# Time mix without GpSimd's products and weight splits, an earlier start of its matmuls, and a clamp by spare PSUM columns

## The diff under test

The mix is computed as h_prev + mix * (h - h_prev) on VectorE alone, one chunk of 128 channels at a time. The loads of the first weights and the order on TensorE change: the first two time mix products come ahead of the keys, and two key groups ahead of the third product. The first two products of the channel mix take weights and tokens unsplit in float32; the splits of the other six blocks are on ScalarE and VectorE. ScalarE copies the first two key groups between its second and its third function of the scans, and none of the weight roundings is left there. In the attention, the score view is 2 x 362 columns wide; the second part has 360 scores and two spare columns that hold the upper limit, so that the running minimum meets it, and L1010 goes. The diff, cut to its core:

```diff
+def mix_tokens(m, dve, own, h, step, wanted, done):
+
+    own.settle()
+    own(dve.tensor_tensor(step, h[:, :, 1:], h[:, :, 0:S], ALU.subtract))
+    own.settle()
+    for to, mix in wanted:
+        for k in range(KC):
+            dve.scalar_tensor_tensor(to[:, k], step[:, k], m.col(mix, k), h[:, k, 0:S], ALU.mult, ALU.add).then_inc(m.sem(done), 1)
...
-        beside()
+        keep_warm(m, pe, 7, 12)
         for i, b in enumerate(self.blocks):
-            pe.wait_ge(m.sem("tm_mixed"), i + 1)
+            if i == 2:
+                beside()
+            pe.wait_ge(m.sem("tm_mixed"), KC * (i + 1))
             linear_channels(m, pe, b, self.a[:, i], i).then_inc(m.sem("tm_mm"), 1)
...
-    def gpsimd(self, pool):
-        m = self.m
-        pool.wait_ge(m.sem("tm_h"), 1)
-        for i in range(3):
-            pool.tensor_tensor(self.b[:, i], self.h[:, :, 0:S], spread(self.keep[:, i]), ALU.mult).then_inc(m.sem("tm_old"), 1)
...
-            ins = dve.tensor_scalar(self.h[:, k, 1:], m.ps[:, 3, k * S:(k + 1) * S], m.col("ln1_g", k), m.col("ln1_b", k),
-                                    ALU.mult, ALU.add)
-            if k < KC - 1:
-                own(ins)
-        own.settle()
-        ins.then_inc(m.sem("tm_h"), 1)
-        dve.wait_ge(m.sem("tm_h"), 1)
-        for i, n in enumerate(("mix_k", "mix_v", "mix_r")):
-            own(dve.tensor_tensor(self.a[:, i], self.h[:, :, 1:], spread(m.col(n, 0, KC)), ALU.mult))
-            own.settle()
-            dve.wait_ge(m.sem("tm_old"), i + 1)
-            dve.tensor_tensor(self.a[:, i], self.a[:, i], self.b[:, i], ALU.add).then_inc(m.sem("tm_mixed"), 1)
+            own(dve.tensor_scalar(self.h[:, k, 1:], m.ps[:, 3, k * S:(k + 1) * S], m.col("ln1_g", k), m.col("ln1_b", k),
+                                  ALU.mult, ALU.add))
+        mix_tokens(m, dve, own, self.h, self.b[:, 0], [(self.a[:, i], n) for i, n in enumerate(("mix_k", "mix_v", "mix_r"))],
+                   "tm_mixed")
...
+        self.whole = 2 if relu else 0
...
-            m.free[b] = (self.sem(f"w_low{i % PAIRS}"), i // PAIRS + 1)
+            m.free[b] = (self.sem("a_mm"), i + 1) if i < self.whole else self.split(i)
...
+    def split(self, i, what="low"):
+
+        n, at = divmod(i - self.whole, PAIRS)
+        return self.sem(f"w_{what}{at}"), n + 1
+
+    def pair(self, i):
+        return self.pairs[:, (i - self.whole) % PAIRS]
...
+        if i < self.whole:
+            return linear_tokens(self.m, pe, self.raw[i], self.plain, bank, start, stop)
+        if i == self.whole:
+            pe.wait_ge(self.m.sem(f"{self.name}_x_low"), 1)
+        pe.wait_ge(*self.split(i))
+        w = self.pair(i)
...
+class NarrowMLP(WideMLP):
+
+
+    def scalar(self, act, gate):
+        self.high(act, 2)
+        self.high(act, 3)
+        self.evac(act, 0)
+        self.high(act, 4)
+        self.evac(act, 1)
+        self.activate(act, 0)
+        gate()
+        self.evac(act, 2)
+        self.high(act, 5)
+        self.activate(act, 1)
+        self.high(act, 6)
+        self.evac(act, 3)
+        self.activate(act, 2)
+        self.high(act, 7)
+        self.activate(act, 3)
+
+    def vector(self, dve, finish, gate):
+        self.low(dve, 2)
+        self.low(dve, 3)
+        self.low(dve, 4)
+        self.split_vector(dve, 0)
+        gate()
+        self.low(dve, 5)
+        self.split_vector(dve, 1)
+        self.low(dve, 6)
+        self.split_vector(dve, 2)
+        self.low(dve, 7)
+        self.split_vector(dve, 3)
+        finish(0)
...
-            pe.wait_ge(m.sem("cm_mixed"), 2)
+            pe.wait_ge(m.sem("cm_mixed"), 2 * KC)
             linear_tokens(m, pe, self.cr, self.a[:, 2], self.GATE_BANK).then_inc(m.sem("cm_cr"), 1)
 
-        pe.wait_ge(m.sem("L0_x_low"), 1)
+        pe.wait_ge(m.sem("cm_mixed"), KC)
...
-    def gpsimd_ahead(self, pool):
-        for i in range(PAIRS - 1):
-            self.mlp.low(pool, i)
-
-    def gpsimd(self, pool):
-        m = self.m
-        pool.wait_ge(m.sem("cm_h"), 1)
-        for i in range(2):
-            pool.tensor_tensor(self.b[:, 1 + i], self.h[:, :, 0:S], spread(self.keep[:, i]), ALU.mult).then_inc(m.sem("cm_old"), 1)
-        self.mlp.low(pool, PAIRS - 1)
...
-        for i, n in enumerate(("cmix_k", "cmix_r")):
-            own(dve.tensor_tensor(self.a[:, 1 + i], self.h[:, :, 1:], spread(m.col(n, 0, KC)), ALU.mult))
-            own.settle()
-            dve.wait_ge(m.sem("cm_old"), i + 1)
-            dve.tensor_tensor(self.a[:, 1 + i], self.a[:, 1 + i], self.b[:, 1 + i], ALU.add).then_inc(m.sem("cm_mixed"), 1)
+            own(dve.tensor_scalar(self.h[:, k, 1:], m.ps[:, 3, k * S:(k + 1) * S], m.col("ln2_g", k), m.col("ln2_b", k),
+                                  ALU.mult, ALU.add))
+        mix_tokens(m, dve, own, self.h, self.b[:, 0], [(self.a[:, 1 + i], n) for i, n in enumerate(("cmix_k", "cmix_r"))],
+                   "cm_mixed")
...
+        self.width = KPARTS[0].stop if clip else KH
...
-        return self.m.ps[0:S, b:b + 2, 0:KH]
+        return self.m.ps[0:S, b:b + 2, 0:self.width]
+
+    def spare(self):
+
+        return self.m.ps[0:S, self.S_BANK + 1:self.S_BANK + 4:2, NKV - self.width:self.width]
...
-            for n in range(2):
+            for n, part in enumerate((slice(0, self.width), slice(self.width, NKV))):
                 for j in range(2):
                     rows = slice(j * P // 2, (j + 1) * P // 2)
-                    last = pe.matmul(self.scores(j)[:, n, :], self.qh[rows, p, :], self.kv.kt[rows, c, n * KH:(n + 1) * KH],
+                    last = pe.matmul(self.scores(j)[:, n, 0:part.stop - part.start], self.qh[rows, p, :], self.kv.kt[rows, c, part],
                                      start=True, stop=True)
...
-            act.wait_ge(self.sem("max"), p + 1)
+            act.wait_ge(self.sem("scores"), 2 * p + 2)
...
+            to = self.pr[:, self.slot(p, j), 0:2 * self.width].rearrange("s (n k) -> s n k", n=2)
+            dve.tensor_scalar(to, self.scores(j), least, None, op, ALU.min, accum_out=self.nmax(p, j)
...
-        def limit(p):
-
-            part = m.nmax[:, self.slot(p, 0):self.slot(p, 0) + 2, 0]
-            dve.wait_ge(self.sem("scores"), 2 * p + 2)
-            dve.tensor_scalar(part, part, CLAMP, None, ALU.min).then_inc(self.sem("max"), 1)
...
+                own(dve.memset(self.core.spare(), CLAMP))
...
+                m.load_block(sp, AT["w", "w_tk"])
+                m.load_block(sp, AT["w", "w_tv"])
                 sp.dma_start(m.ctx_t[:, :, KPARTS[0]], d["ctx"][:, :, KPARTS[0]]).then_inc(m.sem("ctx_load0"), 16)
-                first = AT["kv", "Wk"]
-                m.load_block(sp, first)
-                m.load_block(sp, AT["w", "w_tk"])
+                m.load_block(sp, AT["kv", "Wk"])
+                m.load_block(sp, AT["w", "w_tr"])
                 sp.dma_start(m.ctx_t[:, :, KPARTS[1]], d["ctx"][:, :, KPARTS[1]]).then_inc(m.sem("ctx_load1"), 16)
-                for b in range(RING):
-                    if b not in (first, AT["w", "w_tk"]):
-                        m.load_block(sp, b)
+                for b in range(AT["kv", "Wk"] + 1, RING):
+                    m.load_block(sp, b)
...
-                    if i == 0:
+                    if i == 2:
                         kv0.scalar(act, 0, 2)
-                    if i == 2:
-                        cmix.mlp.high(act, 0)
                     if i == 4:
-                        kv0.scalar(act, 2, 4)
-                        cmix.mlp.high(act, 1)
-                        kv0.scalar(act, 4, 8)
-                        cmix.mlp.high(act, 2)
-                        kv0.scalar(act, 8, 9)
+                        kv0.scalar(act, 2, 9)
...
-                tm.gpsimd(pool)
-                cmix.gpsimd_ahead(pool)
                 inverse_deviation(m, pool, 3)
-                cmix.gpsimd(pool)
```

More of the change, by code:

```diff
@@ L265, in __init__ @@
         self.h = sb("tm_h", [P, KC, S + 1])
-        self.keep = sb("tm_keep", [P, 3, KC])
         self.a, self.b = mixes
@@ L418, with __init__ @@
     A_BANK, T_BANK, Y_BANK = 0, 2, 4
-    def __init__(self, m, name, experts, pairs, bufs, relu):
-        self.m, self.name, self.experts, self.pairs, self.relu = m, name, experts, pairs, relu
+    def __init__(self, m, name, experts, pairs, bufs, relu, plain=None):
+        self.m, self.name, self.experts, self.pairs, self.relu, self.plain = m, name, experts, pairs, relu, plain
         self.n = experts * NJ
+        self.whole = 2 if relu else 0
         self.fast = list(range(self.n)) if relu else [0, self.n - 2, self.n - 1]
         self.lag = 2 if relu else 3
-        self.early, self.late = ((-1, 1), (0,)) if relu else ((), ())
         self.order = mlp_order(experts)
@@ L451, in high @@
             m.wait_block(act, self.raw[i])
-            if i >= PAIRS:
+            if i >= PAIRS + self.whole:
                 act.wait_ge(*self.used(i - PAIRS))
```

(76 more changed lines are left out.)

11 lines of the change are left out of this document (2 added, 9 removed).

## The program it belongs to

```python
h = layer_norm(x, ln1_g, ln1_b);  hp = shift(h)              # one token back
xk = h * mix_k + hp * (1 - mix_k)                            # xv, xr likewise
k, v, r = xk @ w_tk, xv @ w_tv, sigmoid(xr @ w_tr)
x = x + r * wkv(time_decay, time_first, k, v)                # scan over the tokens
h2 = layer_norm(x, ln2_g, ln2_b);  hp2 = shift(h2)
ck = h2 * cmix_k + hp2 * (1 - cmix_k)
cr = h2 * cmix_r + hp2 * (1 - cmix_r)
kk = square(relu(ck @ w_ck))                                 # 512 -> 2048
x = x + sigmoid(cr @ w_cr) * (kk @ w_cv)                     # 2048 -> 512
# cross attention, 16 heads of 32: softmax of scores limited to +-10000
q, k, v = x @ Wq + bq, ctx @ Wk + bk, ctx @ Wv + bv
x = x + softmax(clip(q @ k.T * 32 ** -0.5, -1e4, 1e4)) @ v @ Wo + bo
```

## The kernel as it stood

| | |
|---|---|
| median time | 543.18 us (542.58 to 543.78) |
| the profiled execution | 545.51 us, span of its slowest core 543.7 us |
| span of the eight cores | 524.8 to 543.7 us |
| granted clock of the eight cores | 0.924 to 0.981 |
| busy share of the span | PE 93%, DVE 64%, ACT 50%, POOL 35% |
| 11 to 27 us: PE busy, granted clock | 15.49 of 16.00 us, 1.00 |
| 27 to 50 us | 18.23 of 23.00 us, 0.85 |
| 50 to 62 us | 7.30 of 12.00 us, 0.94 |
| 62 to 76 us | 14.00 of 14.00 us, 0.83 |
| 80 to 98 us | 18.00 of 18.00 us, 0.81 |
| 98 to 142 us | 38.27 of 44.00 us, 0.74 |
| 180 to 416 us | 234.33 of 236.00 us, 0.96 |

### Its profile

One profiled execution on the slowest core, in us unless ns is written; L12 is line 12 of the kernel. 1 busy time (PEld: TensorE's weight loads), 2 busy tenths in 40 slices (PEclk: granted clock), 3 DMA queues, 4 the chain that ended last, 5 costly groups with the idle time before them and its releaser, 6 DMA issues.

```text
span 543.7 us, 7011 instructions; the slowest of 8 cores (524.8 to 543.7 us)
## 1 busy us (share of the span) xinstructions
PE 507.8 (93%) x2763; PEld 362.2 (67%) x2763; DVE 346.1 (64%) x398; ACT 272.7 (50%) x343; POOL 189.7 (35%) x92
## 2 busy tenths in 40 slices
PE   5969699988899999999999999989999999899996
PEld 3845466545668776776777777769897866765543
DVE  5598485468915888999999889874022049526302
ACT  0263363167724876787888878863243156402011
POOL 3035300003330465899998888830000000000000
PEclk9988888868788888899999999999999999899999
DMA  7994240079007797999999999997082136436000
GB/s 211 337 304 147 104 154 1 1 233 309 2 1 244 272 319 271 333 315 331 335 343 342 344 345 321 326 341 247 1 292 109 64 96 205 140 105 208 23 1 15
DMA packets 19424, 109.98 MB, mean 202 GB/s; under 512 B 2279, under 2 KB 3303, under 8 KB 7711
## 3 DMA queue, kind: packets, MB, share of 16 engines
q1 hardware_dynamic: 19392, 109.54, 60.3%
HBM read 109.33 MB, written 0.20 MB: 201 GB/s over the span
## 4 chain that ended last, share of the span: by engine, by line
PE 73%; DVE 9%; issue 6%; ACT 4%; DMA 3%; POOL 3%; SPq 1%; POOLq 0%; DVEq 0%; ACTq 0%
PE ps L471 35%; PE ps L785 7%; PE ps L788 6%; PE ps L244 4%; PE ps L253 3%; PE ps L882 3%; PE ps L231 3%; PE ps L1373 3%; PE ps L225 2%; PE ps L909 2%; PE ps L896 2%; DMA ring<-in_scales 2%; DMA ring<-in_kv 2%; DVE pr L1003 1%; DVE tm_a L690 1%
## 5 line engine op out<-in xcount | busy, mean ns | idle before, releaser
L462 DVE TENSOR_TENSOR pairs<-ring,pairs 128x2048 fp32r<-128x2048 f32 x66 | 161.9, 2455 | 29.7 <-ACT pairs L454 29.4
L454 ACT ACTIVATE pairs<-ring 128x2048 fp32r<-128x2048 f32 (+1 forms) x75 | 138.2, 1843 | 11.0 <-PE ps L471 10.8
L471 PE MATMUL ps<-pairs,xp 128*100 128x512 f32 x432 | 112.8, 414 | 4.6 <-DVE xp L620 4.6
L471 PE MATMUL ps<-pairs,hp 128*100 128x512 f32 x432 | 111.8, 411 | 1.7 <-DVE hp L560 1.5
L471 PEld LDWEIGHTS ps<-pairs,xp 128*100 128x100 f32 x432 | 75.6, 176 | 35.8 <-DVE xp L620 5.4
L471 PEld LDWEIGHTS ps<-pairs,hp 128*100 128x100 f32 x432 | 71.8, 173 | 28.4 <-DVE hp L560 2.0
L219 POOL TENSOR_TENSOR rstd<-mv,power 100x1 f32<-100x1 f32 x11 | 6.1, 551 | 227.3 <-DVE mv L211 227.3
L607 POOL TENSOR_TENSOR hp<-hg,hp 128x400 fp32r<-128x400 f32 x29 | 76.6, 2640 | 2.3
L605 POOL CAST hp<-hg 128x400 fp32r<-128x400 f32 x29 | 58.4, 2015 | 39.9 <-ACT hg L520 21.5
L462 POOL TENSOR_TENSOR pairs<-ring,pairs 128x2048 fp32r<-128x2048 f32 x6 | 27.8, 4626 | 67.0 <-ACT pairs L454 67.0
L510 ACT ACTIVATE hs<-ps 100x512 f32<-100x512 f32 x36 | 21.5, 597 | 39.0 <-PE ps L471 39.0
(11 more groups left out here) (201 smaller groups left out, 671.6 us busy)
## 6 DMA issues: line engine op xcount, KB each, us to landing
ring<-in_w SPq DMA_DIRECT2D x85, 1024.0 KB, 11.2
ring<-in_qw SPq DMA_DIRECT2D x6, 1024.0 KB, 7.6
ring<-in_scales SPq DMA_DIRECT2D x24, 256.0 KB
ring<-in_kv SPq DMA_DIRECT2D x6, 768.0 KB, 12.1
ctx_t<-in_ctx SPq DMA_DIRECT2D x1, 543.0 KB, 6.7
ctx_t<-in_ctx SPq DMA_DIRECT2D x1, 540.0 KB, 12.9
bo_row<-in_bo SPq DMA_DIRECT2D x2, 200.0 KB
lb<-in_lora_b SPq DMA_DIRECT2D x1, 396.0 KB
```

Source lines behind the costliest of these rows:

```text
L454: ins = act.activation(self.pairs[:, i % PAIRS, 0, part], m.slot(self.raw[i])[:, part], ACT.Copy)
L462: eng.tensor_tensor(self.pairs[:, i % PAIRS, 1], m.slot(self.raw[i]), self.pairs[:, i % PAIRS, 0].bitcast(F32), ALU.subtract).then_inc(sel ...
L471: last = pe.matmul(self.m.ps[0:S, bank, :], src[:, a, k, :], w[:, b, k, :], start=start and k == 0 and a == b, stop=stop and k == KC - 1 a ...
```

## Measured

Faster: a run takes 4.8% less time than it did.

| | before | after |
|---|---|---|
| median time | 543.8 us | 519.59 us |
| ratio | | 0.9523 (0.9472 to 0.9574) |
| span of the eight cores in the profile | 524.8 to 543.7 us | 511.4 to 522.2 us |
| mean granted clock of the eight cores | 0.924 to 0.981 | 0.978 to 0.995 |

The kernel became 4.8% faster, by 24.2 us. Of the kernel before one thing has to be known: in its profile four cores run at a granted clock of 0.81 from 69 to 231 us, on three other chips two to eight cores show the lower mean clock that goes with it in 13, in 5 and in 1 of 13 executions, and the slowest core sets the time.

What follows compares the result with a forecast made beforehand. TensorE was taken to set the pace up to 98 us unless VectorE and GpSimd hold it up, VectorE from 125 us. 3.2 + 4.5 - 1.1 + 5 = 11.6 us, less 1 us for clock: 543.2 - 10.6 = 532.6 us, range 525 to 541.

Steps and rivals of the forecast that it cites:

- a loss of 1 us: Granted clock, 0.74 in the attention: a denser TensorE may be granted less, so 1 us is taken off the gain.
- the idle 4.34 us of TensorE: First stretch: TensorE's wait for ScalarE's key group copies goes; less the later start, 3.2 us saved.
- a later start of 1.1 us: First stretch: TensorE starts with the first time mix product near 12.6 us instead of 11.51 us, 1.1 us later.
- not bandwidth-bound: The kernel is limited by engines, not by bandwidth: TensorE up to 98 us, VectorE from 125 us.
- the new order on TensorE: First stretch: time mix product first, keys fill the wait for the scans, ScalarE copies two groups earlier; 3.2 us saved.
- the queue and not the scans would end last: Before the turn back: VectorE's scans lose their stalls under GpSimd, but TensorE's queue ends last; no size given.
- The earlier start: Channel mix: the unrounded first two products need only the mix, not GpSimd's split; of 4.57 us waiting, 4.5 us saved.
- The loss by the unsplit products: Channel mix: each of the first two products costs 4.21 us against 7.35 / 2, about 1.1 us lost.
- The attention: Removing the clamp of two numbers a row frees 7.7 us of VectorE; TensorE follows only in part, 5 us saved.
- The later stages: The expert and later stages keep their time.

## Looking back

### Why the prediction was right in its direction and too small in its size

Main cause: the kernel's own work got some 14 to 17 us shorter, where 11.6 us had been forecast, and the clock gave about 7 us more, where a loss of 1 us had been forecast. The first part is 14.1 us of span on one core whose clock was free of the long 0.81, 16.7 us on the mean of such cores on a chip on which both kernels ran, and 17 us by the medians of different chips (536.6 us of the kernel before where it mostly ran free of it, against 519.6 us). The second is 543.7 less 536.6 us: in its profile the kernel before has four cores that run at a granted 0.81 from 69 to 231 us, and on a further chip two to eight cores with the mean clock that goes with it (0.92 to 0.94) in all 13 executions; the changed kernel ran there at 1.00 nearly throughout, with means of 0.986 to 1.000 in four executions.

**The first 50 us.** The prediction counted the idle 4.34 us of TensorE less a later start of 1.1 us: 3.2 us. Measured on a core that shows no long 0.81 in either profile, the turn back came 6.7 us earlier and the turn of the tokens 5.3 us. Two steps were mis-sized. The work behind the gap was priced too high: the last 18 matmul records of the six key groups had taken 8.31 us, in part at a granted 0.50 (1.2 GHz) because TensorE had just been idle for 4.34 us; without the gap all 36 take 11.10 us, 5.55 us for each half. So the gap cost its length and 2.8 us. The later start was 2.7 us on that core and not 1.1 us (twelve dummy matmuls ahead of the first product take 4.70 us there, 2.87 us on the slowest core), and the first two key groups, now behind the products, gave 2.2 us back. 1.4 us were lost again to a wait nobody had counted: transfers run at about 320 GB/s without a pause up to 41 us, and the values' weights are not there before. That the kernel is not bandwidth-bound there, as the prediction had it, does not hold for this stretch of the changed kernel.

The prediction put this gain down to the new order on TensorE, and that was wrong. With the keys first again and GpSimd still idle, the kernel took 519.3 us, the same as the 519.7 us of the changed kernel. The step that failed is the cause of the idle time: TensorE waited for ScalarE's copy, but ScalarE had waited 4.54 us for VectorE, and VectorE's operation of the scans had taken 4.76 us and not 0.57 us beside GpSimd's split. With the split gone the wait is 0.15 us in the old order too. Filling the two gaps of the kernel before with dummy matmuls left its time where it was (0.998), since the scans, held for 4.8 and 2.2 us in two operations, ended at the same 46.4 us as TensorE's queue. That the queue and not the scans would end last in the changed kernel was right: the scans end at 35.8 us and the queue at 38.0 us on its slowest core. The Trainium skill, GPSIMD Engine Reference, section 8, says that GpSimd shares its SBUF interfaces with VectorE and contends with VectorE's instructions that have two SBUF inputs or use the two-port mode; the traces agree: two-input operations of 0.57 us took up to 4.8 us, while the copies of the scores out of PSUM kept their 0.90 us. The operation on two numbers per row, which took 4.5 us against 0.17, has one tensor input; no run shows why it stalls too.

**The channel mix.** The earlier start was forecast at 4.5 us and measured at 4.8 us: right. The loss by the unsplit products was priced at 1.1 us, and that was right as a price: in the kernel before with those two products alone unsplit, the channel mix took 30.5 us and not 29.2. It came out right by luck, as both durations behind it were slowed ones: 7.35 us in part at 0.50, 4.21 us in part at 0.81. At 1.00 two products take 7.03 us unsplit and 5.79 us split (the latter among the experts). But the stage as a whole became 0.35 us shorter, since its first matmuls no longer run at half clock behind a gap of 4.57 us; with that gap filled and the split products kept it took 27.7 us. 29.2 + 1.3 - 1.5 gives 29.0 us; 28.85 us were measured. A gap of 5 us put back at this place of the changed kernel cost 10.5 us of time (9.5 us on the mean of the cores), of which half is the gap; no core was at the long 0.81.

**The attention.** 5 us were forecast, 4.7 us measured up to the sums and 0.6 us behind them: right, and the reason too. With the limit operation put back into the changed kernel, it stalled for 1.60 and 4.25 us again and the time rose by some 11 us; with the clamp alone changed in the old kernel the stage shrank from 39.1 to 35.4 us and the time by 0.6% (3.3 us). As the mean of the cores, the first is 8.8 us and the second 4.6 us on the cores at the lower clock and 6.2 us on the others, so the two differ less than the times say. What remains of the difference is not shown; on a core of the kernel with the operation put back, TensorE runs at 0.50 to 0.80 from 126 to 138 us, around the end of the attention.

**The later stages** were to keep their time. On the core compared they took 1.5 us more; no run shows why.

**The clock.** The prediction took 1 us off, in the belief that a denser TensorE would be granted less. The opposite happened: 28.9 busy us of 29 at 1.00 in the channel mix after, 28.0 of 28 at 0.81 before. This is the step that failed with the largest miss: 1 us of loss was forecast, about 7 us were gained. The Trainium skill, "TensorE: Matmul & The Clock Gate", Part 1, describes a peak-current limiter that takes a die to 13/16 of the clock (81.2%) once three cores of it run dense matmuls. The level is the 0.81 of the trace; but here it came in pairs of cores, cores 2 and 3 of the same die stayed at 1.00, and the changed kernel, no less dense, has all cores at 1.00 in the channel mix of its profile. The measurement decides.

What brings the 0.81 stays open. Not the gaps: filled, it stayed (five executions of ten, where the kernel before had five of 13), and put back into the changed kernel it did not come. Not the attention: with the clamp alone it stayed. Not the order: with the old one back it stayed away. GpSimd's splits and mix beside the scans, the mix on two engines, ScalarE's roundings beside the scans and the split form of the first two products are left. With three GpSimd operations of weight size put back into the changed kernel, three of four executions are free of it, and one has two cores at a mean of 0.94 that take some 13 us longer, as the pairs of the kernel before do (542 against 530 us); they ran later than the old ones and on a chip where the kernel before showed it in one execution of 13, so they decide nothing. The unsplit products in the old kernel were timed on that chip too. Nor is the changed kernel wholly free of low cores: one of the 13 executions behind its measured time (541.9 us) has four cores of a die at a mean of 0.90 to 0.95. The strongest evidence that the change takes the 0.81 away is the chip on which the kernel before had it in 13 of 13 executions and the changed kernel in none of four.

### What to carry to other kernels

An idle stretch of TensorE is not worth its length but its length and the half clock behind it: 4.3 us idle cost TensorE's queue 7.1 us, 5 us idle cost the kernel 10.5 us, and whatever stands right behind a gap is priced too high in the old profile. Before a gain is put down to one engine's queue, follow its wait back past the engine that released it, and look for a second chain that ends at the same time; here TensorE's wait and the late scans both went back to one stalled operation of VectorE, and the queue and the scans met within 0.4 us. When a profile shows some cores at a lower clock than others for the same work, take the durations from the quick cores and count the difference as a term of its own, with a range that has room for it on both sides.

### What the runs showed of the hardware

- A VectorE operation on 100 x 2 numbers, 0.17 us alone, took 4.25 to 4.48 us beside a GpSimd operation of 128x2048 elements that took 4.51 to 4.52 us: it ended as late as that operation.
- Four of eight cores were at a granted clock of 0.81 from 69 to 231 us while the other four did the same work mostly at 1.00; the low ones came in pairs (0 and 1, 6 and 7), and on three other chips cores of the mean clock that goes with it came in 13 of 13, 5 of 13 and 1 of 13 executions of one and the same kernel.
- A change that leaves TensorE as busy can take this away: on the chip with 13 of 13, the changed kernel showed it in none of four executions. Which part of the change does it is open.
- A stall of VectorE beside GpSimd can show up two engines further on: 4.76 us of VectorE became 4.54 us of idle ScalarE and 4.34 us of idle TensorE.
